# The joint round of a decoder kernel: mixer's turned input in another bank, third norm between the two halves of the mixes, averaged scores by small passes

### Which function is being tuned?

```python
# fourth block, the mixer (x is [time, batch, channel]; all four matrices 256 wide)
xx = _ln(x, ln1_g, ln1_b); xs = _shift(xx)
k = einsum(xx * time_mix_k + xs * (1 - time_mix_k), Wk)
v = einsum(xx * time_mix_v + xs * (1 - time_mix_v), Wv)
r = sigmoid(einsum(xx * time_mix_r + xs * (1 - time_mix_r), Wr))
x = x + einsum(r * _wkv(-exp(time_decay), time_first, k, v), Wo)
...
# fifth block: 4 heads, 77 context rows, the 32 largest scores of each row are kept
scores = einsum('bthd,bghd->bhtg', Q, K) / sqrt(DH)
topv, topi = top_k(scores, 32)
attn = zeros_like(scores).at[bi, hi, ti, topi].set(softmax(topv))
attn_mean = attn.mean(axis=1)                        # over the heads
c_t = einsum('btg,bgd->btd', attn_mean, x_vision @ Wv)
x = layernorm(x_text, ...); scale_in, shift_in = split(c_t @ W_film_in + b_film_in)
y = s4d(x * (1 + gate * scale_in) + gate * shift_in, ...)
xt = x_text + y * (1 + gate * scale_out) + gate * shift_out
h = layernorm(xt, g_ffn, b_ffn)                      # the third norm
xt = xt + gelu(h @ W1 + b1) @ W2 + b2
return layernorm(xt, g_norm_out, b_norm_out)
```

### What does the change do?

The turned input of the mixer goes from batch 3 on into the first bank of `p_S`, and both halves of the mixes read it there; `turn_1` then waits for the scores to have been read, `turn_3` no longer waits for `mixes_B`, and the first film product does. On ScalarE `n_3` stands between `mixes_A` and `mixes_B` while there are mixes to make. `average` takes eight passes of 77 elements that mask and sum in one, and builds the head average by eight passes of 77 in place of one multiplication over 616 and one reduction.

```diff
--- before.py
+++ after.py
@@ -1512,6 +1512,9 @@
             a = 2 * (t % RING)
             return X[:, a:a + 2, :]
 
+        def mixer_turn(t):
+            return p_S[:, 0, :].rearrange("p (k q) -> p k q", k=KD) if t > 2 else p_T
+
         def context_rows(b):
             return slice(P * (b // 2), min(P * (b // 2) + P, ROWS_OF_PARITY))
 
@@ -1853,18 +1856,27 @@
             def average(j):
                 settled()
                 dve.wait_ge(e["ex"], j + 1)
-                chained(v.scalar_tensor_tensor(out=ex[:], in0=wk[:], scalar=TAKEN, in1=ex[:], op0=ALU.is_equal, op1=ALU.mult))
-                settled()
-                chained(v.tensor_reduce(sm[:], ex[:], AX.X, ALU.add))
+                for t in range(2):
+                    for hd in range(H):
+                        last = v.scalar_tensor_tensor(out=ex[:, t, hd, :], in0=wk[:, t, hd, :], scalar=TAKEN, in1=ex[:, t, hd, :],
+                                                      op0=ALU.is_equal, op1=ALU.mult, accum_out=sm[:, t, hd:hd + 1])
+                chained(last)
                 settled()
                 chained(v.reciprocal(rs[:], sm[:]))
                 settled()
                 chained(v.tensor_tensor(rs[:], rs[:], tm[:, 2 * j:2 * j + 2].unsqueeze(2).to_broadcast([P, 2, H]), ALU.mult))
                 settled()
-                chained(v.tensor_tensor(ex[:], ex[:], rs[:].unsqueeze(3).to_broadcast([P, 2, H, J]), ALU.mult))
-                settled()
                 past(dve, e["amp"], j - 1)
-                v.tensor_reduce(am[:], ex[:].rearrange("p t h j -> p t j h"), AX.X, ALU.add).then_inc(e["am"], 1)
+                for t in range(2):
+                    chained(v.tensor_scalar(am[:, t, :], ex[:, t, 0, :], rs[:, t, 0:1], None, ALU.mult))
+                for hd in range(1, H):
+                    for t in range(2):
+                        dve.wait_ge(step["dve"], steps - 1)
+                        last = v.scalar_tensor_tensor(out=am[:, t, :], in0=ex[:, t, hd, :], scalar=rs[:, t, hd:hd + 1],
+                                                      in1=am[:, t, :], op0=ALU.mult, op1=ALU.add)
+                        if hd < H - 1 or t == 0:
+                            chained(last)
+                last.then_inc(e["am"], 1)
 
             def film(j, t):
                 if t == 0:
@@ -2059,11 +2071,11 @@
             def mixes_A(t):
                 act.wait_ge(d["T1"], t + 1)
                 past(act, d["rp"], t - 1)
-                affine(mix, p_T, scaleA, biasA, 3, 0, d["mA"])
+                affine(mix, mixer_turn(t), scaleA, biasA, 3, 0, d["mA"])
 
             def mixes_B(t):
                 past(act, d["mix"], t - 1)
-                affine(mixB[:, t % 2], p_T, scaleB, biasB, 3, 0, d["mB"])
+                affine(mixB[:, t % 2], mixer_turn(t), scaleB, biasB, 3, 0, d["mB"])
 
             def channel_mixes_A(t):
                 act.wait_ge(z["T2"], t + 1)
@@ -2243,12 +2255,14 @@
                     mixes_A(t + 1)
                     if n == 0:
                         keep_context(4, 5)
+                    if 0 <= i < B:
+                        n_3(i)
                     mixes_B(t + 1)
                 if n == 1:
                     keep_context(8)
                 if 0 <= i < B:
-                    n_3(i)
-                if 0 <= i < B:
+                    if t + 1 >= B:
+                        n_3(i)
                     turned_3(i)
                 if 0 <= j < B:
                     exps_E(j)
@@ -2281,10 +2295,10 @@
         def _(pe):
             te = nc.tensor
 
-            def turn(x):
+            def turn(x, to=p_T):
                 for a in range(2):
                     for kb in range(KD):
-                        last = te.transpose(p_T[:, kb, a * P:(a + 1) * P], x[:, a, kb * P:(kb + 1) * P], k["ident"][:])
+                        last = te.transpose(to[:, kb, a * P:(a + 1) * P], x[:, a, kb * P:(kb + 1) * P], k["ident"][:])
                 return last
 
             def rows_times(x, W, to):
@@ -2296,8 +2310,11 @@
 
             def turn_1(n, t):
                 pe.wait_ge(d["n1"], t + 1)
-                latest(pe, (f["h6T"], n - 4), (z["cB"], n - 1), (d["mB"], n))
-                turn(n1D).then_inc(d["T1"], 1)
+                if t > 2:
+                    pe.wait_ge(e["sc"], n - 1)
+                else:
+                    latest(pe, (z["cB"], n - 1), (d["mB"], n))
+                turn(n1D, mixer_turn(t)).then_inc(d["T1"], 1)
 
             def mixed(m, to):
                 for o in range(KD):
@@ -2407,6 +2424,7 @@
             def film(j, t):
                 if t == 0:
                     pe.wait_ge(e["amT"], j + 1)
+                    latest(pe, (d["mB"], j + 3))
                     pe.wait_ge(cw[f"vw{j % 2}"], 16 * (j // 2 + 2))
                 else:
                     pe.wait_ge(e["hs"], 2 * j + 1)
@@ -2435,7 +2453,7 @@
 
             def turn_3(n, i):
                 pe.wait_ge(e["n3"], i + 1)
-                latest(pe, (d["mB"], n + 1), (f["h6T"], n - 4), (z["cB"], n - 1))
+                latest(pe, (f["h6T"], n - 4), (z["cB"], n - 1))
                 turn(n3).then_inc(e["T3"], 1)
 
             def hidden(i, half):
```

### What did one profiled run look like?

How to read it: one execution, slowest core, us unless ns; L and a number is a source line. 1 busy time by engine, 2 the same in 40 slices (tenths; PEclk the granted TensorE clock), 3 DMA queues, 4 the chain that set the end, 5 groups by cost and what they waited for, 6 DMA issues and landing times.

```text
span 1797.8 us, 27973 instructions
## 1 busy us (share of the span) xinstructions
PE 1606.7 (89%) x8584; PEld 1323.5 (74%) x8584; DVE 1278.7 (71%) x4255; ACT 909.8 (51%) x1943; POOL 651.2 (36%) x1005
## 2 busy tenths in 40 slices
PE   6899999998399999997969999999999999998774
PEld 4677777787389999883647787778778877877553
DVE  3467776676337776224578999999999999997751
ACT  1444444443143222226657766667776667764231
POOL 1122232321201101005544556666655666552111
PEclk9899999999599999998989999999999999999867
DMA  9993000000596675636110000000000000000000
GB/s 247 289 289 98 13 18 13 13 13 13 190 307 219 177 205 181 180 125 243 58 38 11 14 20 20 20 12 8 20 19 20 20 14 7 8 14 14 6 6 12
DMA packets 145477, 143.47 MB, mean 80 GB/s; under 512 B 22587, under 2 KB 128525, under 8 KB 145074
## 3 DMA queue, kind: packets, MB, share of 16 engines
q1 hardware_dynamic: 128321, 119.78, 22.1%
q10 hardware_dynamic: 13936, 13.50, 2.3%
q0 software_dynamic: 3072, 8.39, 1.4%
HBM read 87.71 MB, written 53.94 MB: 79 GB/s over the span
## 4 chain that ended last, share of the span: by engine, by line
PE 34%; ACT 10%; DVE 6%; issue 3%; POOL 1%; DMA 0%; ACTq 0%; POOLq 0%; DVEq 0%
PE E_pU L2453 6%; PE E_pY L2463 5%; PE E_pS L2414 3%; PE E_pK L2346 3%; PE E_pK L2305 3%; PE E_pY L2293 3%; PE E_pY L2356 2%; ACT E_mix L2044 2%; ACT E_mixB L2044 2%; PE E_pU L2423 2%; PE E_pY L2305 1%; PE E_pT L2287 1%; ACT E_ex L2105 1%; ACT E_hid L2119 1%; PE E_pS L2382 1%
## 5 line engine op out<-in xcount | busy, mean ns | idle before, releaser
L1294 ACT ACTIVATE F_uT<-F_puT,F_b 128x128 f32<-128x128 f32 x312 | 88.3, 371 | 205.6 <-PE F_puT L1351 145.7
L1351 PEld LDWEIGHTS F_puT<-F_hT,F_W 128*128 128x128 f32 x1248 | 150.2, 198 | 11.1 <-DVE F_hT L1089 9.0
L1351 PE MATMUL F_puT<-F_hT,F_W 128*128 128x128 f32 x1248 | 152.0, 282 | 6.6 <-DVE F_hT L1089 6.6
L1599 POOL TENSOR_SCALAR E_var<-E_mv 128x2 f32<-128x2 f32 x80 | 44.7, 558 | 292.4 <-DVE E_mv L1719 291.0
L1364 PE MATMUL F_py<-C_W,F_uT 128*128 x624 | 141.2, 379 | 0.6 <-DVE C_shared L1101 0.6
L1364 PEld LDWEIGHTS F_py<-C_W,F_uT 128*128 128x128 f32 x624 | 115.5, 190 | 15.1 <-issue 1.0
L2453 PE MATMUL E_pU<-E_xT,E_W 128*128 128x256 f32 x512 | 122.4, 395 | 4.5 <-ACT E_hid L2193 2.3
L2356 PE MATMUL E_pY<-E_Wcv,E_hid 128*128 128x256 f32 x512 | 116.6, 381 | 8.6 <-issue 8.2
L2453 PEld LDWEIGHTS E_pU<-E_xT,E_W 128*128 128x128 f32 x512 | 101.8, 200 | 20.7 <-ACT E_xT L2185 3.0
L2463 PE MATMUL E_pY<-E_W,E_hid 128*128 128x256 f32 x512 | 115.6, 379 | 0.1
L2346 PE MATMUL E_pK<-E_cmix,E_Wck 128*128 128x256 f32 x512 | 115.3, 379 | 0.0
(11 more groups left out here) (432 smaller groups left out, 4142.0 us busy)
## 6 DMA issues: line engine op xcount, KB each, us to landing
F_W<-in_L_ffn_W SPq DMA_DIRECT2D x39, 1024.0 KB, 6.1
sorted_x<-zero SPq DMA_DIRECT2D x8, 4096.0 KB, 31.6
C_W<-in_L_ffn_W ACTq DMA_DIRECT2D x8, 1024.0 KB, 7.5
F_xs<-sorted_x SPq DMA_DIRECT2D x39, 128.0 KB, 2.7
F_b<-in_L_ffn_b SPq DMA_DIRECT2D x39, 128.0 KB, 3.1
sorted_y<-C_shared ACTq DMA_DIRECT2D x39, 128.0 KB, 3.0
context_film<-E_W SPq DMA_DIRECT2D x8, 512.0 KB
out<-E_tB SPq DMA_DIRECT2D x16, 256.0 KB, 2.2
```

The source lines that it names most:

```text
L1294: last = nc.scalar.activation(uT[:, i % 2, f, :], p_uT[:, i % 2, half, (f % 4) * P:(f % 4 + 1) * P], ACT.Gelu, bias=b1[:, i % 2, f:f + 1])
L1351: last = nc.tensor.matmul(p_uT[:, i % 2, half, (f % 4) * P:(f % 4 + 1) * P], W1[:, i % WB, kb, f * P:(f + 1) * P], hT[:, i % 2, kb, :], st ...
```

### How long did it take before?

| | |
|---|---|
| time, median of 3 | 1791.28 us |
| the profiled execution | 1799.51 us, its span 1797.8 us |
| TensorE matmuls, weight loads | 1606.7 us (89%), 1323.5 us |
| VectorE, ScalarE, GpSimd | 1278.7, 909.8, 651.2 us |
| mean granted clock of TensorE | 0.945 of full speed |
| one joint round with all five stages (1258.60 to 1311.30) | 52.70 us; TensorE 50.74, VectorE 49.29, ScalarE 37.93, GpSimd 33.31 busy; clock 1.00 |
| a round of the end, without the time mix (window 1600 to 1650) | of 50.00 us TensorE 44.75, VectorE 45.73 busy |

### Faster or slower?

Run time went down by 0.59%.

| | before | after |
|---|---|---|
| time, median of 8 | 1791.22 us (1788.22 to 1802.87) | 1782.38 us (1779.33 to 1785.99) |
| ratio of the two over all runs, 95% interval | | 0.9941 (0.9919 to 0.9963), that is 7 to 15 us |
| span of the profiled execution | 1797.8 us | 1779.0 us |
| a full joint round, from last film product to last film product, mean of nine | 52.70 us | 52.10 us |
| start of the profile to the first film product (code that the change leaves alone, but for the first average) | 936.9 us | 925.5 us |

What follows compares the result with a forecast made beforehand. TensorE, busy 50.7 of 52.7 us a round, was taken as the bound, with VectorE limiting what is kept of its wait. Gains of 11.4 us (twelve rounds) and 1.8 us (three behind) made 13 us: 1778 us, range 1768 to 1790.

Steps and rivals of the forecast that it cites:

- TensorE's wait of 0.99 us before the turn of the third norm would go: TensorE in a full joint round: norm ready about 2.7 us sooner, if GpSimd delivers by about 1288.5; saves 0.99 us a round.
- VectorE decides how much of it is kept, by what the average saves plus 0.07 us: VectorE, filter's result to last film addition: no pause, 0.07 us of slack, so some 0.9 to 1.0 us a round is kept.
- the average would take 3.1 to 3.2 us, 1.0 less than 4.14: VectorE's average: two batches of eight at 1.19 us, two tiny operations at some 0.45, small dependence waits, sums assumed free.
- twelve rounds gain 0.95 us, 11.4 in all: The twelve rounds with both mixes and the third norm: each shorter by 0.95 us, 11.4 us together.
- the rounds behind give 1.8 us: Three rounds behind the twelve, VectorE nearly full: the shorter average may give some 0.6 us each, 1.8 us.
- it comes to 1778 us, 13 less: Whole kernel: gains together 13 us, 0.7%, giving 1778 us; chance of landing within 1% given as 0.68.
- The strongest way to the slower side, 0.30 us for each small pass: VectorE's average takes 5.3 us, film product waits in about 15 rounds, 1807 us; slower by over 1% given 0.10.

### Why was the prediction right, and where its sum was off?

The main cause of the measured outcome: two chains of equal length closed the joint round. On one, TensorE waited 0.99 us for ScalarE's second half of the mixes and third norm before it could turn that norm; on the other, VectorE went without a pause from the filter's result to the last film addition, which frees the bank of the last film product. The change took the 0.99 us off the first and 0.63 us off the second. The round gave what the shorter of the two savings is, 0.60 us: 52.70 became 52.10 us. Either half alone gave almost nothing: 52.70 us with the norm and the bank but the old average (1791.86 us in all, ratio 0.9994), and 52.67 us with the new average but the old order (1790.33 us, 0.9982), both beside 1793.64 us for the kernel before. Both together gave 0.9941, 1782.38 us beside 1791.22.

The norm's place and the mixer's own bank were not run apart. The timeline says why the first needs the second: ScalarE's second half of the mixes reads the turned input until 1278.47, 1.2 us after the norm was turned at 1277.26. In one common bank the turn would have had to wait for it, an estimated 1.2 us.

Point by point:

- **That TensorE's wait of 0.99 us before the turn of the third norm would go.** It did in every full round; the turn follows the matmuls without a pause. GpSimd's reciprocal deviation came in time, by 0.03 us: it is ready at 1274.61, and the norm starts on ScalarE at 1274.64, right behind the first half of the mixes. That narrow margin was not what the gain hung on, as the norm ends 1.5 us before it is turned.
- **That VectorE decides how much of it is kept, by what the average saves plus 0.07 us.** The mechanism is right, and it is what the two halves run alone show. The 0.07 us was no slack: the last film addition ends 0.06 us before the film product in the kernel where TensorE waits for it, so that is how long the release takes. The round kept 0.60 us for 0.63 us saved.
- **That the average would take 3.1 to 3.2 us, 1.0 less than 4.14.** This is the term that was mis-sized: it takes 3.51 us and saves 0.63. The eight passes that mask and sum start 160 ns apart, near the 150 ns assumed (1.19 us for eight searches for a maximum), and take 1.40 us up to the next operation (1291.92 to 1293.32). The two tiny operations take 0.44 us, as assumed. The eight that build the average take 1.60 us up to the next operation (1293.76 to 1295.36) and are the dear ones: the six of them that multiply and add start 210 ns apart. Each of these waits for the one before the last, which produced its input, and the estimate priced them as independent; that the wait makes the difference is argued, as no run has these passes without it.
- **That twelve rounds gain 0.95 us, 11.4 in all.** Eleven full rounds gained 7.1 us, 579.70 to 572.62, at a clock of 1.00. The round before them, the first with a third norm, lost 0.6 (58.20 to 58.78 us), and the clock is not the reason: TensorE's busy time is 55.7 us in both, and its idle time rose from 2.48 to 3.04 us. There the norm waits 2.44 us for GpSimd, and ScalarE now holds the second half of the mixes behind it. With the new average alone this round's idle time was 1.97 us, and with the norm's place and the bank alone 3.03 us. The forecast had priced no round where the norm comes late. After the change ScalarE's timeline shows the norm's wait, and TensorE's the wait of 1.26 us that this makes, which the kernel before has not:

```profile
962.59 1.09 ACT L2044 ACTIVATE E_n<-E_fo,E_nmr,E_rs 128x256 f32<-128x256 f32 x2 [2.44 <-POOL E_nmr L1607]
967.37 3.72 PE L2471 MATMUL E_pU<-E_xT,E_W 128*128 128x256 f32 x16 [1.26 <-ACT E_xT L2197]
```

- **That the rounds behind give 1.8 us.** They gave 0.9 us: 0.6 in the first (52.22 to 51.60) and 0.3 in all that follows (at a clock of 0.82 against 0.81). The average alone gave the same 0.9 there.
- **That it comes to 1778 us, 13 less.** The terms measured in the two profiles are +0.6, -7.1, -0.6 and -0.3, together -7.4 us (860.9 to 853.5 from the first film product to the end); the medians say -8.8, and the ratio's interval of 7 to 15 us holds both. So the path and the direction were right, and the sum of 13.2 us was 5.8 too large: 3.4 in the eleven rounds, where the average saved 0.63 us for the 1.0 assumed, 1.5 in the round before them, and 0.9 in the rounds behind. The 1.4 us by which the medians say more than the profiles are within what the early stages vary.
- **The strongest way to the slower side, 0.30 us for each small pass.** It did not come about: the passes start 0.16 us apart in the first eight and 0.21 us apart in the last six.

The rest of TensorE's wait can be named. With the closing batch's two bounding operations moved behind the film, VectorE frees the film's bank 1.06 us of work sooner, the new wait of 0.46 us goes, and the round falls to 51.75 us. The kernel then took 1780.64 us (ratio 0.9926, interval 0.9894 to 0.9957). That it is faster than the change is shown by the round and by the stretch from the first film product to the end (849.1 against 853.5 us), not by the medians. With the same move but the old average, a round took 52.37 us: with all large passes in it, it is still 0.33 us shorter than before, and TensorE waits 0.43 us for the averaged scores.

Two things in the Trainium skill bear on this. Its page "VectorE: DVE Perf Modes", section "The TRN2 errata", says that small operations pay a fixed cost each and advises tiles of 512 elements or more; it states 58 + FD cycles at 0.96 GHz, by which 77 elements would take an estimated 141 ns. The 160 ns between starts is near that. A fixed cost fits the trace: eight masking passes of 77 elements with their sums take 1.28 us (eight times 0.16), where the one masking pass of 616 without sums took 0.84 us to the next start (1305.78 to 1306.62 before); how much of the difference is the sums' is not shown. Yet the sixteen small passes won here, 3.51 us against 4.14, and they stream 2 x 616 elements where the large ones streamed 4 x 616: the passes over the data that fell away were worth more than the fixed parts that came. Its page "Perfetto Trace Analysis", section "Optimization Strategy", advises finding the gaps of the engine that should be full and what blocks it. That finds the 0.99 us. VectorE's rows before showed a second blocker behind it, as the last film addition ended 0.07 us before its bank was taken, and the runs of each half alone confirmed that it held the round at 52.70 us.

### What carries over to other kernels?

Before a wait in a periodic schedule is priced, follow the other engines round the same period: where one of them has no idle time between two points of contact with the bound engine, and its last result arrives just as it is taken, it is a second bound of equal length, and shortening either alone gives nothing. Price a chain of small dependent operations by a row of dependent ones (here 210 ns), not by a row of independent ones of another kind (150 ns). Look at the first round of a pipeline by itself: the change that gained 0.6 us in each full round lost 0.6 us there. And compare a stretch at the same clock (here eleven rounds at 1.00, steady to 0.05 us) rather than two spans, when the gain is half a per cent.

### What did the runs show of the hardware that was not expected?

- The sum that a masking pass of 77 elements writes out has a row of its own (0.08 us), which runs beside the next pass (both start at 1292.08): passes start 160 ns apart, against 150 for a search for the eight largest in the same 77 elements. So the sum seems to cost little, though no run has the same passes without it.
- A multiply-add of 77 elements that waits for the result of the one before the last starts 210 ns after its predecessor; the two multiplications before them, which wait for nothing of each other, start 170 ns apart.
- In unchanged code the start of the joint part varied from 925.5 to 939.5 us over the six profiles, 14 us, with granted clocks of 0.92 to 0.95 over the stretch from 460 us to it. That is nearly twice what the change saves in the joint part.
